# Attention's next-tile scores placed between the products of the first chunk's inverse

## What was changed

`scores` is split into its wait and its single products. For every tile but the last, the next tile's 16 score products are issued between the 8 products of `hop_u` of chunk 0, after the projection of slot 1 and not before it. The mask of the scores moves on VectorE from the end of slot 1 to the head of slot 2, before that slot's other work. The number of instructions and their operands stay.

```diff
--- before.py
+++ after.py
@@ -1004,14 +1004,20 @@
                             mm = pe.matmul(pG[cols(c, C), f, cols(n)], kk, kk, start=True, stop=True)
                 mm.then_inc(s_G, 1)
 
+            def scores_wait(t):
+                least(pe, s_N, capped(t + 5 if t % 2 and not late_gram(t - 2) else t + 4))
+
+            def score(t, n, f, c):
+                p = t // 2
+                return pe.matmul(pG[cols(c, C), f, cols(n)], kq[p % KQ_RING][half(f), n, tok(t, c)],
+                                 kq[p % KQ_RING][half(f), DC + n, tok(t, c)], start=True, stop=True)
+
             def scores(t):
-                p = t // 2
-                least(pe, s_N, capped(t + 5 if t % 2 and not late_gram(t - 2) else t + 4))
+                scores_wait(t)
                 for n in range(HH):
                     for c in range(2):
                         for f in range(2):
-                            mm = pe.matmul(pG[cols(c, C), f, cols(n)], kq[p % KQ_RING][half(f), n, tok(t, c)],
-                                           kq[p % KQ_RING][half(f), DC + n, tok(t, c)], start=True, stop=True)
+                            mm = score(t, n, f, c)
                 mm.then_inc(s_Pp, 1)
 
             def merge_w(t):
@@ -1081,6 +1087,24 @@
                                        skip_group_check=True)
                 mm.then_inc(s_Op, 1)
 
+            def hop_u_and_scores(t):
+                if t < FUSED:
+                    pe.wait_ge(s_TT, t + 1)
+                else:
+                    pe.wait_ge(s_X, 2 * t + 2)
+                pe.wait_ge(s_R, 2 * t + 1)
+                scores_wait(t + 1)
+                r = cols(0, C)
+                for n in range(HH):
+                    for f, between in ((0, ((1, 1), (0, 0), (1, 0))), (1, ((0, 1),))):
+                        g = HH * f + n
+                        u_mm = pe.matmul(pC[r, f, cols(n)], TT[t % TT_RING][r, cols(g)], Rs[r, cols(g)], start=True, stop=True)
+                        if (n, f) == (HH - 1, 1):
+                            u_mm.then_inc(s_Up, 1)
+                        for sf, sc in between:
+                            s_mm = score(t + 1, n, sf, sc)
+                s_mm.then_inc(s_Pp, 1)
+
             def oT_turn(t):
                 pe.wait_ge(s_on, t + 1)
                 least(pe, s_x2g, t)
@@ -1204,15 +1228,17 @@
                         hop_r(u, s // 3)
                     if tile_ok(u) and s in (2, 5):
                         hop_o(u, s // 3)
-                    if s == 1 and tile_ok(u + 1):
-                        scores(u + 1)
+                    if s == 1 and u == -1:
+                        scores(0)
                     if even and pair_ok(pk):
                         project(3 * DC * pk + s)
                     if not even and pair_ok(pq) and not (pq == PAIRS - 1 and s >= 4):
                         project(3 * DC * pq + SLOTS + s)
                     if old == PAIRS - 1 and even and s < 2:
                         project(3 * DC * old + SLOTS + 4 + s)
-                    if tile_ok(u) and s in (1, 4):
+                    if s == 1 and tile_ok(u) and tile_ok(u + 1):
+                        hop_u_and_scores(u)
+                    elif tile_ok(u) and s in (1, 4):
                         hop_u(u, s // 3)
                     if opening(u, s) in (2, 3):
                         xT(opening(u, s))
@@ -1580,6 +1606,8 @@
                 for s in range(SLOTS):
                     if s in (0, 3) and tile_ok(u):
                         residual(u, s // 3)
+                    if s == 2 and tile_ok(u) and tile_ok(u + 1):
+                        mask_scores(u + 1)
                     if s == 0 and FUSED <= u < NT:
                         scaled_x(u)
                     if even and pair_ok(old):
@@ -1649,8 +1677,8 @@
                             conv(g0 + 4 + s)
                     if s == 1 and tile_ok(u - 3):
                         logits(u - 3)
-                    if s == 1 and tile_ok(u + 1):
-                        mask_scores(u + 1)
+                    if s == 1 and u == -1:
+                        mask_scores(0)
                     if s == 5 and tile_ok(u - 1) and u - 1 != NT - 7:
                         make_x2(u - 1)
                     if s == 5 and even and pair_ok(pk + 1) and pk + 1 > 1:
```

## The program it belongs to

```python
def step(S, inp):
    q_, k_, v_, b_ = inp
    u = b_[..., None] * (v_ - jnp.einsum('bhk,bhkv->bhv', k_, S))
    S = S + jnp.einsum('bhk,bhv->bhkv', k_, u)
    o = jnp.einsum('bhk,bhkv->bhv', q_, S)
    return (S, o)
_, o = jax.lax.scan(step, S0, (qt, kt, vt, bt))
```

## Where the time went without the edit

| | |
|---|---|
| median of 3 runs | 1340.87 us (1340.82 to 1346.39) |
| profiled execution, its own time | 1338.51 us |
| its span in the trace | 1336.8 us |
| PE busy | 1290.6 us, 97% of the span |
| DVE busy | 870.6 us, 65% |
| ACT busy | 373.0 us, 28% |
| scores, first and last start | 93.3 and 508.1 us |
| `hop_u`, first and last start | 119.0 and 544.4 us |

### Profiler output for the unedited kernel

One profiled execution on the slowest core, in us unless ns is written; L12 is line 12 of the kernel. 1 busy time (PEld: TensorE's weight loads), 2 busy tenths in 40 slices (PEclk: granted clock), 3 DMA queues, 4 the chain that ended last, 5 costly groups with the idle time before them and its releaser, 6 DMA issues.

```text
span 1336.8 us, 27783 instructions
## 1 busy us (share of the span) xinstructions
PE 1290.6 (97%) x8722; PEld 809.6 (61%) x8723; DVE 870.6 (65%) x2426; ACT 373.0 (28%) x816; POOL 336.6 (25%) x396
## 2 busy tenths in 40 slices
PE   8969999999998999999999999999999999999996
PEld 7857777887776556444444555555555555555553
DVE  5896698669658424735111577777777777777775
ACT  5745555555443224120100011111111111111111
POOL 1211224222223112214553021212212122122212
PEclk9989999999998999999999999999999999999999
DMA  5525742733457394265456556566666565554420
GB/s 160 106 41 117 105 113 71 155 106 81 106 123 183 90 254 105 88 217 184 189 189 240 155 130 132 117 157 132 137 136 137 127 139 129 130 137 70 76 49 6
DMA packets 208515, 171.08 MB, mean 128 GB/s; under 512 B 71472, under 2 KB 160560, under 8 KB 208432
## 3 DMA queue, kind: packets, MB, share of 16 engines
q1 hardware_dynamic: 135056, 114.16, 32.6%
q0 software_dynamic: 16496, 34.23, 12.7%
q10 hardware_dynamic: 56880, 21.54, 7.4%
HBM read 91.06 MB, written 82.73 MB: 130 GB/s over the span
## 4 chain that ended last, share of the span: by engine, by line
PE 54%; DVE 2%; issue 0%; POOLq 0%; DVEq 0%; ACT 0%
PE pD L2185 15%; PE pG L2165 14%; PE pU L2174 14%; PE pG L2129 3%; PE pU L2129 3%; PE pD L2148 3%; DVE ups L2075 1%; PE pU L2123 1%; PE pD L2143 0%; POOLq L1900 0%; DVE w L1787 0%; DVE w L1788 0%; DVE route_keep L1786 0%; DVE qf L1799 0%; DVE q L1806 0%
## 5 line engine op out<-in xcount | busy, mean ns | idle before, releaser
L2075 DVE STREAM_TRANSPOSE ups<-a 32x96 f32<-32x96 f32 (+1 forms) x1264 | 330.3, 261 | 42.7
L1972 POOL DMA_INDIRECT out<-y,ix x79 | 123.0, 1557 | 479.3 <-ACT y L2028 321.8
L2185 PE MATMUL pD<-w,ups 128*128 (+1 forms) x474 | 216.7, 592 | 3.6 <-DVE ups L2075 3.6
L2165 PE MATMUL pG<-w,xsT 128*128 x632 | 199.9, 458 | 0.0
L2174 PE MATMUL pU<-w,xsT 128*128 x632 | 199.9, 459 | 0.0
L2165 PEld LDWEIGHTS pG<-w,xsT 128*128 128x128 f32 x632 | 119.5, 189 | 88.4 <-issue 37.5
L2174 PEld LDWEIGHTS pU<-w,xsT 128*128 128x128 f32 x632 | 120.1, 190 | 66.9
L951 PE MATMUL pProj<-front_region 128*128 128x256 f32 x624 | 154.7, 391 | 2.0 <-ACT front_region L697 1.6
L2185 PEld LDWEIGHTS pD<-w,ups 128*128 128x128 f32 (+1 forms) x474 | 90.1, 190 | 96.8 <-issue 80.5
L1314 DVE SCALAR_TENSOR_TENSOR front_region<-front_region,cw 128x256 f32<-128x256 f32 x288 | 133.3, 504 | 13.8 <-ACT front_region L733 10.3
L951 PEld LDWEIGHTS pProj<-front_region 128*128 128x128 f32 x624 | 112.9, 190 | 20.3 <-ACT front_region L733 2.1
(11 more groups left out here) (240 smaller groups left out, 1568.3 us busy)
## 6 DMA issues: line engine op xcount, KB each, us to landing
w<-in_up_T SPq DMA_DIRECT2D x16, 1408.0 KB, 6.7
slot_rows<-zeros SPq DMA_DIRECT2D x79, 266.0 KB, 6.8
xs<-slot_rows ACTq DMA_DIRECT2D x316, 64.0 KB
w<-in_down_T SPq DMA_DIRECT2D x16, 512.0 KB, 8.7
front_region<-in_L_attn_hidden_states SPq DMA_DIRECT2D x16, 256.0 KB, 3.2
x2r<-in_L_attn_hidden_states SPq DMA_DIRECT2D x16, 256.0 KB, 4.6
partial_sums<-x2r SPq DMA_DIRECT2D x16, 256.0 KB, 3.6
x_normed<-x2n SPq DMA_DIRECT2D x16, 256.0 KB, 2.1
```

Source lines behind the costliest of these rows:

```text
L1972: pool.indirect_dma_start(out=flat, out_offset=bass.IndirectOffsetOnAxis(ap=ix[1 - par][:, 0:1], axis=0), in_=y[1 - par][:, :], in_offset= ...
L2075: dve.transpose(aT[par][B * to:B * to + B, 0:n, rows], a[rows, 0:len(IC) * P].rearrange("p (c n) -> p c n", c=len(IC))[:, 0:n, B * to:B * ...
L2165: mm = pe.matmul(pG[0][:, 0:I], xsT[par][:, k, :], w[:, bass.ds(slot, 1), 2 * I * k:2 * I * k + I], start=(k == 0), stop=(k == DC - 1))
L2185: mm = pe.matmul(pYq[:, :], aT[1 - par][0:m, c, :], down[0:m, :, UPW + D * c:UPW + D * (c + 1)], start=(c == 0), stop=(c == 2))
```

## Timing with the edit

Run time stayed within half a per cent, down by 0.30%.

The kernel with the change took 1340.18 us (median of 18 executions, 1335.54 to 1345.74), the kernel before 1343.15 us in the same runs: ratio 0.9970, 95% interval 0.9958 to 0.9982. A second set of 12 executions gave 1339.27 us and again 0.9970 (0.9957 to 0.9983). So the change saves about 4 us by the ratio, 0.3%, and 3.0 us by the medians of the first set. The profiled execution has a span of 1333.8 us, 3.0 us less than before. One of 21 executions of the kernel before, beside the last two experiments, took 1674.34 us at a granted clock of 0.749 and is in none of the ratios.

What follows compares the result with a forecast made beforehand. TensorE's own stretch, nearly without idle time in the attention stage (about 93 to 545 us), was taken as the bound. Terms: -1.0 us, up to +1.0 us lost cover; 1340.87 - 0.6 = about 1340.3 us, range 1337.0 to 1343.5.

Steps and rivals of the forecast that it cites:

- Interleaving on other quarters brings nothing: Scores and first inverse product on TensorE: first quarter full either way, so the interleaved pair still takes 1.54 us.
- One change of array shape saved per tile, 0.1 us, 1.0 us in all: TensorE, tiles 0 to 9: scores before a projection cost 0.62 us, 0.10 more than back to back; 1.0 us gained.
- Cover lost behind the projection, up to 1.0 us: First inverse product on TensorE starts without scores as cover; at most two short right-hand-side waits grow by 0.5 us.
- the longest wait, 2.2 us ahead of a second chunk: TensorE's wait for the right-hand side in the second chunk, 2.2 of 4.0 us in all; the change leaves it.
- The copy behind the product comes no later: Product ends at about the old time, so the copy TensorE waited 2.7 us for in eight times is not delayed.
- The mask costs nothing, since VectorE waits for the logits anyway: Moved mask on VectorE is free: VectorE already waits 20.0 us in nine times for logits computed behind the scores.

Runs made afterwards that it cites:

- the last two experiments: TensorE's changed order, mask at head of slot 2 only in the inverse's tiles (1338.63 us) or only in the others (1346.60 us); kernel before 1342.49 us.

## Looking back

### Why the prediction was right in direction and range, and too small

The prediction had 1340.3 us within 1337.0 to 1343.5 us and within 0.5% of before as by far the likeliest; measured were 1340.18 us and a ratio of 0.9970. That the two times lie 0.1 us apart is luck: the forecast started from 1340.87 us, the median of three executions, and 18 executions of the same kernel had 1343.15 us. It reckoned with 0.6 us saved, against 3.0 us by the medians and about 4 us by the ratio.

The main cause of the outcome is the mask's place on VectorE. TensorE's changed order without the mask's move took 1344.05 us, the mask's move without TensorE's order 1340.86 us, and both together 1339.27 us, with 1343.23 us for the kernel before in the same set. So the mask's move was worth 2.4 us with the old order and 4.8 us with the new one, and the new order alone saved nothing. Point by point:

*Interleaving on other quarters brings nothing: right.* The prediction reckoned that the first quarter is full, 24 instructions of 64 ns, 1.54 us. The interleaved pair takes 1.54 us in the trace, and with the interleaving undone but the place kept also 1.54 us; that kernel took 1340.89 us, the changed one 1339.27 us beside it, with intervals of the ratios (0.9962 to 0.9990, 0.9957 to 0.9983) that overlap. So no gain from the neighbours shows.

*One change of array shape saved per tile, 0.1 us, 1.0 us in all: right mechanism, mis-sized.* The first chunks of tiles 0 to 9 became shorter by 134.40 - 131.52 = 2.9 us together. Of this, 2.3 us come with TensorE's order alone, the rest with the mask's move, most of it in tile 3, where with TensorE's order alone changed the transposes waited 0.41 us for VectorE. In four of the even tiles the gain is 0.16 us: the scores 0.10 us, as said, and the product behind them 0.05 us. In the odd tiles two changes of shape go and not one, for about 0.35 us in four of the five: there the scores had stood between two full-size groups, and those are shorter as well, the projection 1.82 and not 1.92 us, the transposes' start-to-start 0.50 and not 0.58 us. The prediction counted one change in each tile, and of it only the scores themselves (0.62 against 0.52 us).

*Cover lost behind the projection, up to 1.0 us: about half of it.* Waits for the right-hand side fell from 4.0 to 3.5 us, and the wait for the inverse's last scaling, once, rose from 0.4 to 1.3 us, 0.4 us more in sum. The prediction had the longest wait, 2.2 us ahead of a second chunk, as left alone by the change; it fell to 1.93 us, and to 1.57 us with the mask alone moved. The copy behind the product comes no later, as said: the waits ahead of the output products are 2.7 us in all before and after.

*The mask costs nothing, since VectorE waits for the logits anyway: the step that failed.* It weighed the mask only as a cost, looked at the total of VectorE's waits, 20.0 us, and so missed the tiles in which VectorE does not wait. In tiles 2 and 3, and 6 and 7, VectorE also makes the inverse, and works nearly without pause until the right-hand side of the second chunk of tile 3 or 7, for which TensorE waits. There the mask's place decides:

- With TensorE's order changed and the mask left, the kernel took 1344.05 us against 1343.23 before: the 2.3 us that TensorE won in its first chunks were lost. The later scores held VectorE for 2.08 us ahead of the inverse's first pieces, the waits grew from 1.30 and 2.24 us to 2.46 and 2.59 us, and the clock fell behind both.
- With the mask alone moved it took 1340.86 us (ratio 0.9982).
- With both, the changed order and the mask moved only in the tiles with parts of the inverse, 1338.63 us; with the mask moved only in the other tiles, 1346.60 us. By the ratios of these two and of the kernels with the mask moved everywhere and nowhere, the move in the tiles with parts of the inverse is worth 6 to 7 us of the 8.0 us between them; the rest is the move in the other tiles, which costs 1 to 2 us or nothing.

Why the mask's place matters even with the old order is seen in tile 3. Before, the mask (0.6 us) stood ahead of a 128x768 multiply of VectorE, which so started at 207.26 us, while GpSimd was at its own multiply; VectorE's took 1.80 us. VectorE before:

```profile
206.12 1.23 DVE L1466 TENSOR_TENSOR prod_a<-route_keep,zc 128x1024 f32<-128x1024 f32 x1
207.26 1.80 DVE L1466 TENSOR_TENSOR prod_b<-route_keep,zc 128x768 f32<-128x768 f32 x1
```

GpSimd before:

```profile
206.72 1.52 POOL L638 TENSOR_TENSOR osb<-osb,ro 128x512 f32<-128x512 f32 x1
```

After, VectorE comes first by 0.04 us and takes 0.95 us, and GpSimd's takes 1.80 us. VectorE after:

```profile
207.81 0.95 DVE L1492 TENSOR_TENSOR prod_b<-route_keep,zc 128x768 f32<-128x768 f32 x1
208.67 0.68 DVE L1393 TENSOR_TENSOR PT<-pG,causal 128x512 f32<-128x512 f32 x1
```

GpSimd after:

```profile
207.85 1.80 POOL L638 TENSOR_TENSOR osb<-osb,ro 128x512 f32<-128x512 f32 x1
```

GpSimd's multiply in all 16 tiles of the kernel before, shortest, median and longest in ns, has 1.04 us as its usual time:

```profile
L638 POOL TENSOR_TENSOR osb<-osb,ro x16: 1042/1044/1660, 147.3 to 559.7; 128x512 f32<-128x512 f32 x16
```

So before, it was itself held for 0.48 us, behind VectorE's 128x1024 multiply, and then held VectorE's 128x768 one for 0.85 us. With the mask alone moved VectorE's multiply took 0.95 us too. The six 128x256 instructions behind it took 2.90 and not 2.70 us, while GpSimd's multiply still ran, and 0.85 - 0.20 = 0.65 us is what TensorE's wait in tile 3 fell by (1.30 to 0.64 us). That it was GpSimd's multiply which held VectorE's is read from these starts and ends; no kernel here took GpSimd's multiply away. And that VectorE comes first hangs on 0.04 to 0.06 us: so it was in tiles 3 and 7 of all five traces with the mask moved there, but in tile 11 of the same five GpSimd stayed 0.08 us ahead and VectorE's multiply took 1.80 us as before.

The Trainium skill, "SBUF — State Buffer", section "Who interferes with whom", says that a VectorE instruction with two SBUF inputs and a GpSimd instruction that reads SBUF contend for one port pair, and that whichever starts first holds it while the other stands still. The traces agree: each multiply that started behind one of the other engine's ran longer than its usual 0.95 or 1.04 us, and it ended 0.8 to 0.9 us after the other one had ended (209.06 against 208.24 us before, 209.65 against 208.76 us after).

*The clock was left out of the prediction.* A wait costs more than its length if the granted clock falls behind it. The mean clock of the executions was 0.9853 before and 0.9856 after, so the change itself gains hardly anything there. But it was 0.9842 with TensorE's order alone and 0.9822 with the mask moved in the wrong tiles, 0.9859 with it in the right ones. By these, (0.9859 - 0.9822) x 1340 = 5.0 us of the 8.0 us between the last two are clock, an estimate, as if TensorE had been busy all that time. Their traces come out alike: with the mask moved in the wrong tiles the parts from the second chunk of tiles 3 and 7 to the next tile are 3.1 and 3.8 us longer, and only 1.4 and 0.7 us of that are wait. The Trainium skill, "TensorE: Matmul & The Clock Gate", section "What's actually happening", says that the clock follows how busy TensorE has lately been, and that where the change of level falls differs from execution to execution. The traces agree that it differs: behind the same wait of 1.93 us in the same kernel the clock fell in one execution and not in another.

What stays open: how much of the saving each part holds in the full change. The mask alone gives 0.9982 and the two together 0.9970, with intervals of 0.0013 to each side, so TensorE's order adds 1.6 us by the medians (1340.86 to 1339.27) where its own trace shows 2.3 us in the first chunks; the executions do not tell these apart. Nor is it known whether the stop of 0 to 1.6 us in tile 1, which no semaphore explains and which four of the six traces with TensorE's new order show and neither of the two with the old one, is a cost of that order.

### What to carry to other kernels

Interleaving small matrices on other quarters of the array brought nothing here, where one quarter was already full: count the instructions per quarter. What helps is to put groups of the same array shape next to each other, 0.16 to 0.17 us in this kernel for each change of shape that went. And when work moves later on one engine, look for its consumer's place on the other engines, above all in the tiles where that engine has no slack: the same move of the scores, a saving of 0.3% with their mask moved along, gave nothing without it, and the sum of an engine's waits does not show which tiles those are.

### What the runs showed of the hardware that was not expected

- At each change between full-size and 64x64 groups TensorE lost 0.16 to 0.17 us (0.16 us where one change went, 0.34 us where two went), and part of it shows in the neighbour: the same projection took 1.92 us behind 64x64 products and 1.82 us behind 128x128 transposes.
- A VectorE multiply of 128x768 took 0.95 or 1.80 us, by whether it started 0.04 us ahead of GpSimd's 128x512 multiply or 0.54 us behind it; 0.08 us behind it cost it the same. GpSimd's took 1.04 us in the median of its 16 calls and 1.80 us when it started 0.04 us behind.
- TensorE's clock fell behind a wait of 1.57 us in one execution, fell behind 1.93 us in one execution of four, and fell behind all five waits of 2.24 us and more that were traced in the second chunks of tiles 3 and 7.
